# Attention over edges: more records placed before the stage, a running maximum without a table of bins, and loads issued earlier

## The diff under test

The shares of the columns change. Table 0 leaves 152 columns to the masks instead of 112, and 71 columns of table 1 are sent in the placing stage, behind the 66 that are left of table 0; the attention sends one column a group from the fifth group on.

```diff
-LATE = 112
-COLS0 = 32, 37, 186, EJ - LATE - 255
-COLS1 = ET // K - 4 + (ET // K - 4) // 2, 30, 10, 156, EJ - 410
+LATE = 152
+COLS0 = 32, 32, 187, EJ - LATE - 251
+COLS1 = 71, ET // K - 4, 30, 10, EJ - (ET // K - 4) - 40 - 71 - 59, 59
@@ place_edges (the Sender's call is split into begin and finish)
+        @block.sync
+        def _(sp):
+            for u in range(2):
+                sp.wait_ge(stored[u], 16 * (NT // 2))
+
         @block.gpsimd
         def _(pool):
-            send(pool)
+            send.begin(pool)
+            more.begin(pool)
+            send.finish(pool)
@@ project, SP's program
-            for u in range(2):
-                sp.wait_ge(stored[u], 16 * (NT // 2))
@@ attend, POOL's program
-            sends = [0 if g < SLOTS else 1 + g % 2 for g in range(GROUPS)]
+            sends = [0 if g < SLOTS else 1 for g in range(GROUPS)]
...
+            more.finish(pool)
```

In the attention the table `mrun` goes. Each group's maximum `mnew` lies in one of 4 slots, and `reset`, made once before the loop from the bins (a comparison on DVE, spread over the partitions by one matmul), holds minus a large number for a group that opens a new bin and 0 otherwise:

```diff
@@ attend, DVE's program
+                def running_maximum(out, done):
+
+                    v.scalar_tensor_tensor(out=out, in0=mnew[s3][:, :], scalar=reset[:, bass.ds(g2, 1)], in1=tmax[:, :],
+                                           op0=ALU.add, op1=ALU.max).then_inc(done, 1)
+
...
-                    v.tensor_copy(at[0], e[s1][:, :, :]).then_inc(high, 1)
...
-                    bin2 = bin_of(dve, g2)
...
-                    v.tensor_tensor(mnew[:, :], tmax[:, :], m, ALU.max).then_inc(mnew_ready, 1)
...
-                    v.tensor_copy(mparts[:, 0, :], mnew[:, :]).then_inc(m_high, 1)
...
+                    running_maximum(mparts[:, 0, :], m_high)
+                    running_maximum(mnew[s2][:, :], mnew_ready)
...
-                    v.tensor_scalar(m, mnew[:, :], 0.0, None, ALU.add).then_inc(m_kept, 1)
@@ attend, ACT's program
+                if 1 in parts:
+                    g = t - 1
+                    act.wait_ge(e_done, g + 1)
+                    wait_positive(act, spread_turned, g - 3)
+                    nc.scalar.activation(spread_at(s1, 0), e[s1][:, :, :], ACT.Copy).then_inc(high, 1)
```

Loads go out earlier in three places:

```diff
@@ layer_norm "ln1" (ahead=m.load issues the mixture's 12 loads on SP)
+                if ahead is not None:
+                    ahead(sp)
@@ convolve, SP's program; EARLY = 9 groups of 4 columns
-            sp.dma_start(recs[:, :, :], table1.rearrange("(p t) w -> p t w", p=P)[:, 0:ET1, :]).then_inc(loaded, 16)
+            sp.dma_start(recs[:, 0:EARLY * K, :], table[:, 0:EARLY * K, :]).then_inc(early_loaded, 16)
...
+            sp.dma_start(recs[:, EARLY * K:, :], table[:, EARLY * K:ET1, :]).then_inc(all_loaded, 16)
@@ convolve, DVE's program (ACT waits for all_loaded in step 5 too, POOL for the second indices at group 9)
-            dve.wait_ge(loaded, LOADED)
+            dve.wait_ge(wf1_loaded, 16)
...
+                if isinstance(t, int) and t == 5:
+                    dve.wait_ge(all_loaded, 16)
+                    v.tensor_copy(rowidx[:, EARLY * K:], recs[:, EARLY * K:, NG]).then_inc(prep, 1)
@@ routed, the stage "place" ahead of "moe"
+            @block.sync
+            def _(sp):
+                for u in two:
+                    e = sp.value_load(expert[0:1, u:u + 1], min_val=0, max_val=EX1 - 1)
+                    for n, (w, view) in enumerate(((w1, v1), (w2, v2), (w3, v3))):
+                        load(sp, w[u], view, e, w_s[u][n])
```

246 lines of the change are left out of this document (134 added, 112 removed).

## The computation

```python
# 1: attention over the edges of each destination node (8 edge types, 4 heads)
feat_all = einsum('ni,rhid->rnhd', inputs, conv_weights)
e = leaky_relu(el[type, src] + er[type, dst], 0.2)
m = segment_max(e, dst)
ex = exp(e - m[dst])
h = segment_sum(ex / segment_sum(ex, dst)[dst] * feat_all[type, src], dst) + h_bias
# 2: a shared MLP, and 4 small expert MLPs of which 2 count for each node (the mixture)
# 3: convolution, over the 40000 edges whose ends are kept, 20 attributes each
msg = x[col] * (silu(rbf @ Wf1 + bf1) @ Wf2 + bf2)
agg = segment_sum(msg, row)         # then two dense layers and a batch norm
# 4: 16 routed experts of hidden size 512, 2 for each node
```

## Baseline

| | us |
|---|---|
| median of 3 runs | 3579.28 (3573.96 to 3586.25) |
| the profiled execution | 3581.9 |
| its span, first to last instruction | 3580.2 |
| PE busy | 2937.3 (82%) |
| DVE busy | 2129.1 (59%) |
| ACT busy | 1385.3 (39%) |
| POOL busy | 2135.9 (60%) |
| mean granted clock of PE | 0.897 |

### Profiler output for the unedited kernel

One profiled execution on the slowest core, in us unless ns is written; L12 is line 12 of the kernel. 1 busy time (PEld: TensorE's weight loads), 2 busy tenths in 40 slices (PEclk: granted clock), 3 DMA queues, 4 the chain that ended last, 5 costly groups with the idle time before them and its releaser, 6 DMA issues. The chain is left out here.

```text
span 3580.2 us, 65835 instructions
## 1 busy us (share of the span) xinstructions
PE 2937.3 (82%) x16592; PEld 2071.6 (58%) x16593; DVE 2129.1 (59%) x5052; ACT 1385.3 (39%) x3859; POOL 2135.9 (60%) x2086
## 2 busy tenths in 40 slices
PE   5399893888888888887389529999999987599996
PEld 1288651444444444444355327877787865488886
DVE  8511455877787788777533428888888845511110
ACT  1223103777677777776123213333333323022221
POOL 3677674777777777775477556666666610144442
PEclk8599995998999899898599669999999996799998
DMA  4444201233333333354000132323232321366564
GB/s 119 129 134 143 73 2 50 76 74 74 74 74 74 74 75 75 73 75 53 14 18 10 51 111 84 86 84 86 84 86 84 85 27 45 106 170 185 136 160 109
DMA packets 196221, 299.33 MB, mean 84 GB/s; under 512 B 55052, under 2 KB 141877, under 8 KB 195446
## 3 DMA queue, kind: packets, MB, share of 16 engines
q0 software_dynamic: 92864, 169.84, 21.7%
q1 hardware_dynamic: 103286, 128.71, 11.0%
HBM read 231.14 MB, written 71.03 MB: 84 GB/s over the span
## 5 line engine op out<-in xcount | busy, mean ns | idle before, releaser
L954 POOL DMA_INDIRECT att_got<-feat,att_rowidx x588 | 598.5, 1018 | 225.7 <-issue 166.6
L1501 POOL DMA_INDIRECT conv_got<-xtab,conv_rowidx x500 | 489.8, 980 | 294.2 <-DVE conv_msg L1608 163.1
L300 POOL DMA_INDIRECT table<-l0a_rec,l0a_addr x357 | 366.6, 1027 | 179.5 <-issue 109.0
L1553 PE MATMUL conv_pf<-conv_wf,conv_act 128*128 128x256 f32 x2000 | 453.6, 380 | 0.0
L1125 PE MATMUL att_psum<-att_f,att_onehot 128*128 128x260 f32 x1176 | 378.8, 451 | 66.7 <-DVE l_acc L1023 66.4
L1553 PEld LDWEIGHTS conv_pf<-conv_wf,conv_act 128*128 128x128 f32 x2000 | 380.4, 190 | 64.9 <-issue 0.3
L1030 DVE TENSOR_REDUCE att_tmax<-att_pmax 128x4 f32<-128x2048 f32 x147 | 336.2, 2287 | 39.4 <-PE att_pmax L1176 39.3
L1519 ACT ACTIVATE conv_act<-conv_p,conv_bf 128x512 f32<-128x512 f32 x250 | 158.4, 684 | 508.5 <-PE conv_p L1545 508.5
L300 POOL DMA_INDIRECT table<-recs_rec,recs_addr x255 | 247.6, 971 | 158.8 <-issue 78.1
L1066 ACT ACTIVATE att_f<-att_got,att_ex 128x64 f32<-128x64 f32 x1176 | 310.8, 336 | 1.4 <-issue 1.0
L2001 PE MATMUL moe_p<-moe_xT,moe_w 128*128 128x128 f32 x2368 | 283.5, 277 | 24.5 <-DMA moe_w<-in_L_ffn_w 11.5
(11 more groups left out here) (378 smaller groups left out, 5064.9 us busy)
## 6 DMA issues: line engine op xcount, KB each, us to landing
moe_w<-in_L_ffn_w SPq DMA_DIRECT2D x96, 512.0 KB, 5.8
feat<-proj_out SPq DMA_DIRECT2D x30, 1040.0 KB
att_got<-feat,att_rowidx POOLq DMA_INDIRECT x588
conv_got<-xtab,conv_rowidx POOLq DMA_INDIRECT x500, 2.8
xtab<-ln_row SPq DMA_DIRECT2D x60, 128.0 KB, 1.7
table<-recs_rec,recs_addr POOLq DMA_INDIRECT x469, 2.1
table<-l0a_empty SPq DMA_DIRECT2D x25, 240.0 KB
conv_recs<-table SPq DMA_DIRECT2D x1, 6000.0 KB
```

The costliest lines, as they stand in the source:

```text
L300: self.nc.gpsimd.indirect_dma_start(out=self.table, out_offset=bass.IndirectOffsetOnAxis(ap=self.addrs[:, j:j + 1], axis=0), in_=self.recs ...
L954: nc.gpsimd.indirect_dma_start(out=got[u][:, k, :], out_offset=None, in_=feat, in_offset=bass.IndirectOffsetOnAxis(ap=rowidx[:, g * K + k: ...
L1501: nc.gpsimd.indirect_dma_start(out=got[g % 3][:, k, :], out_offset=None, in_=xtab, in_offset=bass.IndirectOffsetOnAxis(ap=rowidx[:, g * K ...
L1553: ins = nc.tensor.matmul(pf[b][:, k, :], act1[s3][:, h, (2 * b + k) * P:(2 * b + k + 1) * P], wf2[:, h, :], start=(h == 0), stop=(h == 1))
```

## A guess before measuring

POOL's rate of issuing gathers and scatters was taken to bound the attention. Terms +43 - 90.4 - 8 - 14 - 4 = -73.4 against the profiled 3581.9 gave 3508.5, or 3506 us on the median's footing; range 3474 to 3553.

## Timing with the edit

Change in run time: -2.3%.

The changed kernel takes 3495.25 us (median of 4 runs, 3483.50 to 3502.42) against 3578.11 for the kernel before, timed beside it: a ratio of 0.9769, 95% interval 0.9751 to 0.9786. The forecast was 3506, in a range of 3474 to 3553.

A forecast was written before the change was run, and what follows sets the result against it.

The forecast's parts named there:

- Attention: Attention stage: four gathers and one scatter a group run near POOL's rate, 6.80 us instead of 7.415, -90.4 us.
- the surplus of 0.155: Attention: time a group takes above POOL's own 6.645 us, assumed much as before (0.145), giving 6.80.
- POOL's rate is reached: Rival, attention: with less DVE work in the chain the group falls to 6.645 us, total 3483; chance 0.17.
- The clock: Rival, attention: the lowered granted clock holds the chain at 7.1 us a group, total 3550; chance 0.16.
- The second floor: Attention: limit right behind POOL, the dependent chain from one maximum to the next, falling from about 6.5 to 6.3-6.5 us.
- Placing stage: Placing stage: more columns and scatters, POOL still ends it, at 598 instead of 555 us; term +43.
- The 26.65 us between the seam's two ends: From the placing stage's last scatter to the attention's first gather, POOL waiting for DVE's indices; forecast change 0.
- The rule of the Trainium skill: Placing stage: DVE's tile masks take the port pair shared with GpSimd and block POOL, 24 us more, total 3530; chance 0.03.
- Layer norm and projection: Layer norm before the projection: five scatters fewer, -6.3 us; projection: one scatter more, term 0, at most 1.27.
- Early loads: Loads issued earlier: mixture weights -8 us, convolution records -14, experts' weights -4; rival of no effect, 3532, chance 0.03.
- The other side: Rival, attention: ScalarE's new order becomes the loop and DVE's maximum waits; at 7.6 us a group, total 3623; chance 0.05.
- My 1.6 us of slack before the copy of the scores: Attention: ScalarE's copy of the scores ends at 1263.4, DVE wants it at 1265.06, so 1.6 us to spare.

The follow-up runs named there:

- the last experiment: Changed kernel with 17 scatters moved from stages POOL ends to stages another engine ends, 4 of them to the projection: 3468.68 us, ratio 0.9707 to before.

## Review

### Why the prediction was right

**Attention.** Forecast 6.80 us a group and -90.4, as POOL's stretch over 147 groups; in that measure 985.43/147 = 6.70, and -103.4 from first gather to join. In the steady part the group takes 6.61; the rest of the 6.70 is the slow start of the stage. The mechanism was right, by the two kernels that have half of the change each: with the old columns POOL stays full at 7.39, with the new ones even the old code reaches 6.79. Two sizes were off. The scatter was taken at 1.373 us and costs 1.309, so POOL's floor is 6.595 and not 6.645. And the surplus of 0.155 that I carried over from before was POOL's wait for freed buffers (24.1 us in the earlier trace rows, 0.20 a group, of which the prices 1.318 and 1.373 held a part already). With the new columns the new code all but removes it (0.03 a group, 0.21 with the old code); the place of z has its share in that (0.25 with z ahead of f), the share of the products is not shown. So the rival "POOL's rate is reached", to which I gave 0.17, is what happened in the steady part of this stage.

**The clock** as a bound of its own (0.16) did not come. From 700 to 1560 us the granted clock was 0.91 before, and it followed the columns first: 0.91 with the new code and the old columns, 0.97 with the old code and the new columns, 1.00 in the changed kernel.

**The second floor** was put at 6.3 to 6.5, since work left DVE's chain; it stayed at 6.49. The step that failed is the one that counted the table of bins, its register load and the copy of the scores as part of the loop. The low part starts 2.21 us behind the start of the maximum before (1258.47) and with the transposition first (1205.45): what was taken off DVE had stood beside this loop. And the new order makes a second loop, over the turned one-hot, the shrinking and eT on ScalarE, of the same length. It cost next to nothing here, because POOL's 6.595 lies at the chain's 6.58.

**Placing stage.** Forecast +43 with the earlier start in it, measured +43.6 at POOL's last scatter and +40.8 at the first gather. Beside the columns 119 scatters took 168.8 us, 1.418 each, where 119 at 1.422 were forecast. The 26.65 us between the seam's two ends, which I had put at no change, became 23.82. With the old code and the new columns they are 23.27, with the new code and the old columns 27.03, so it comes with the columns: by the diff the stage no longer waits for the landing of its last scatters, which the attention now does at its end. The rule of the Trainium skill that I weighed ("SBUF — State Buffer", section "Who interferes with whom") would have made the 40 new masks of tiles hold POOL up, if they run in the mode that it names. Whether they do, no run shows. The trace after shows no such hold, as the one before showed none. Masks and scatters in order of time:

```profile
411.71 1.21 DVE L723 TENSOR_TENSOR place_lane_is<-all_ramp,l0a_late_lane 128x1024 f32<-128x1024 f32 x1
...
411.83 1.93 POOL L304 DMA_INDIRECT table<-l0a_rec,l0a_addr  x1 [0.30 <-issue]
...
412.84 4.40 DVE L727 TENSOR_SCALAR place_tile_is<-all_ramp,l0a_late_tile,l0a_late_value 128x588 f32<-128x588 f32 x8
...
415.48 0.97 POOL L304 DMA_INDIRECT table<-l0a_rec,l0a_addr  x1 [0.30 <-issue]
```

The scatter that starts beside the mask of lanes takes 1.93 us, one that lies wholly beside the masks of tiles 0.97. Over the stage, the 19 scatters beside a mask of lanes take 1.78 us on the mean, the 43 beside masks of tiles 1.02.

**Layer norm and projection.** -6.3 forecast, -6.7 measured; the projection +1.2, at the bound of 1.27 for one scatter more: POOL was less hidden there than I took it to be, as the four further scatters of the last experiment showed too.

**Early loads.** Mixture -8, measured -8.6 in the stage (5 to 9 over the other traces). Convolution -14, measured -16.4 in this pair, of which 12.8 lie ahead of TensorE's first matmul; against the two other traces with late loads it is 6 to 11, so the near hit of this pair is in part luck, and the 1.5 us to be given back were too few. ScalarE waits 2.01 us for the rest of the records; where the others go is open. Experts -4: 3.6 us at the first product and nothing at the end.

**The sum** came closer than its terms. Between the two traces the attention gave 13 us more than forecast, and the experts, +6.6 instead of -4, gave 10.6 less. That these two nearly cancel is luck.

**The other side** (0.05): slower if ScalarE's order became the loop. It did become one of the two loops, but no longer than the other. The distance was small: with the products in their old places the group takes 7.37 us at full clock and 9.02 on the mean. My 1.6 us of slack before the copy of the scores was the wrong place to look; the loop that closes goes through the transposition and the shrinking.

### What to carry to other kernels

Where an engine that only issues transfers is full, count its issues stage by stage and move them to stages that another engine ends: here 71 scatters moved were worth 94 us in one place and cost 40 in another, and 13 more, moved again, saved 17.5 where they had stood and cost nothing where they went. Before costing a rewrite of the code beside it, take the moved work alone: without the move the rewrite of the attention was worth next to nothing, with it 26 us, and one instruction in its old place takes that back. A new order on several engines has to be followed around every loop that it closes, since what looks like a gain on one engine (early products) may only be the condition for the order of another. And where a group's mean moves, its clock has to be read beside it: a slightly longer loop and a fallen clock look alike in the mean.

### What had not been expected

The traces differ most at the start of the attention. The windows from 640 to 700 us and from 700 to 1560 us, in the changed kernel:

```profile
640.00:700.00 60.00, 57.05 (x299) 26.48 (x299) 36.55 (x93) 36.27 (x123) 33.03 (x35) 0.64 0.25 66
700.00:1560.00 860.00, 799.82 (x5728) 415.50 (x5728) 729.85 (x1826) 710.45 (x2478) 658.99 (x652) 1.00 0.38 82
```

In the first of them the granted clock is 0.64; without the scatters it is 0.50 (the lower level, 1.2 GHz, all through), with late loads 0.89, in kernels whose first four groups are alike. At the lower level a group takes 10.1 us by the timeline instead of 6.5, some 3.6 us more. There are three such groups in the changed kernel's trace, five without the scatters, six with z ahead of f, and none with late loads, with the transposition first or with the scatters moved. Ahead of it TensorE is busy for 1.50 us of the 57 from 575 to 632. What ends the lower level sooner in one run than in another stays open. Up to six groups are up to 22 us, which would be enough for the spread of the changed kernel's runs (3483.50 to 3502.42); that the spread comes from there is not shown, since only one of these runs has a trace.

Afterwards the changed kernel holds the full clock (1.00, 2.4 GHz) to the end of the window; the kernel before had 0.91 in the same stretch, and of the kernels with half of the change the one with the new code and old columns 0.91, the one with the old code and new columns 0.97 (in this order):

```profile
700.00:1560.00 860.00, 742.59 (x5090) 393.43 (x5090) 685.89 (x1851) 618.76 (x2084) 654.87 (x639) 0.91 0.32 74
700.00:1560.00 860.00, 772.01 (x5136) 395.93 (x5133) 656.29 (x1632) 636.99 (x2213) 651.76 (x642) 0.91 0.31 75
700.00:1560.00 860.00, 771.89 (x5583) 412.06 (x5582) 740.98 (x2031) 673.18 (x2285) 643.90 (x635) 0.97 0.34 80
```

DVE's waits for gathered rows ahead of z (from 700 to 1600 us) go the same way: 75.0 us before, 44.7 and 17.9 in these two, 3.0 in the changed kernel.
